# Top-64 frequency selection in two halves inside the spectra and synthesis stages, broadcast attention rows, and projection tiles between inverse steps

## Chip, core and metric

The kernel runs on one core of a Trainium2 chip. The metric is the time of one execution in microseconds of device time. Smaller is better.

## What is computed

Three residual parts follow one another. The first and the last are a mixture of experts on a layer-normalised input; the middle one is an attention in the frequency domain. Sizes: 16 batches, 1024 positions, 256 columns, 16 heads of 16 columns, 8 experts, 513 frequencies per head, of which 64 are chosen.

```python
x = L0_attn_query
x = x + 0.5 * _L0_ffn_ref(_layernorm(x, axis=-1), L0_ffn_gate_w, L0_ffn_expert_w)
x = x + _L0_attn_ref(_layernorm(x, axis=-1), L0_attn_Wq, L0_attn_bq, L0_attn_Wk, L0_attn_bk, L0_attn_Wv, L0_attn_bv, L0_attn_Wo, L0_attn_bo)
x = x + 0.5 * _L0_ffn_ref(_layernorm(x, axis=-1), L0_ffn_gate_w, L0_ffn_expert_w)
# _L0_attn_ref, cut:
q_freq = jnp.fft.rfft(q, axis=2)          # k, v alike
q_energy = jnp.abs(q_freq).mean(axis=-1)
_, idx = jax.lax.top_k(q_energy, k_top)   # 64 of 513, per batch and head
attn_score = (q_top.real * k_top_freq.real).sum(-1) / (D_HEAD ** 0.5 + eps)
attn = jax.nn.softmax(attn_score, axis=-1)[..., None]
src = (attn * v_top.real).astype(out_freq.dtype)
out_freq = out_freq.at[bi, hi, idx].set(src)   # elsewhere the mean of q_freq
out_time = jnp.fft.irfft(out_freq, n=L_q, axis=2)
return out @ Wo + bo
# _L0_ffn_ref, cut: every row goes through the one expert with the highest gate score
return x + jnp.einsum('bsef,bse->bsf', expert_out, onehot)
```

## The kernel before

Five stages follow one another, each a block of five instruction streams (PE, DVE, ACT, POOL, SP) that work through semaphores. A stage begins when every engine has ended the one before. The order of the work inside a stage is written out by hand, engine by engine; there is no planner.

1. `first_experts`: layer norm, gate, rows scattered to their expert's region in DRAM, expert products. The expert weights `w_expert` (128 x 2 x 2112 numbers) are brought into SBUF here and stay there to the end of the kernel.
2. `spectra_stage`: a loop over 16 batches b. POOL gathers the batch's rows. DVE takes the layer norm's statistics (`statistics`, `scales`, two batches ahead), and PE does a forward transform as 32 matmuls against a table (`dft`, L1073). DVE joins the two halves of that (`combine`, L1208, then `X_low`, L1219). PE projects to q, k and v (`project`, L167 to L169), and sums over each head's columns give an energy and a score for each frequency (`sums`, L1111). PE's order is project(b), dft(b+1), sums(b). The energies of a batch go to a DRAM array `es` (16 rows per batch). Frequencies 0 and 512 of all batches are done in one piece at the stage's end (36 small matmuls, four more for their sums, four small transfers).
3. `selection_stage`: two groups of 128 rows (a row is one batch and head) are loaded from `es`. DVE finds the top 64 of each row by eight turns of MAX8 (L1307) and MATCH_REPLACE8 (L1310), then a mask `outside`, and a softmax with one ACT exponential. `attn` and `outside` are written to DRAM.
4. `synthesis_stage`: a prologue and a loop over 16 batches, in groups of four (s = b % 4). SP loads the batch's residual rows `sy_x` (`load_x`, L1401, 1088 KB, three buffers) and its 16 rows of `attn` (`load_at`, L1406, 32 KB). PE spreads each of these rows over its head's 16 columns with two matmuls against a 0/1 table (`spread`, L1490). DVE multiplies that by the v spectrum (`attend`, L1709). PE multiplies by Wo in four units of four matmuls (`project`, L1512). ACT and DVE split the result in a high and a low part. PE does the inverse transform in four steps (`inverse(b, j)`, 14 matmuls each, L167 to L169 and L1569), and DVE adds it to the residual rows (`residual`, L1737, L1741). DVE then takes the best expert of each row (`choose`, L1747 to L1752). In the next iteration PE counts places (`rank`, L1576) and DVE makes the slots (`settle`, L1765). POOL scatters the batch's rows in eight indirect transfers (L1845). `load_x(b+2)` waits until the scatter that used its buffer has landed, and the next `load_at` stands behind it in SP's queue. Once per group, PE transposes `outside` (`prepare`) and builds that group's kernels (`kernels`, twelve to fourteen matmuls for each of two parts); SP copies their rows to staging tiles (`arrange`, eleven transfers per batch) and ACT rounds them (`place_rows`).
5. `last_experts`: SP loads 136 tiles of rows, PE transposes and multiplies them with `w_expert` (L1927), DVE adds and normalises, POOL writes them out in 136 indirect transfers (L1896).

## Time and profile before

| | |
|---|---|
| median of 3 runs | 1372.93 us (1367.82 to 1373.38) |
| the profiled execution, own time | 1371.9 us |
| its span, first to last instruction | 1370.1 us |
| mean granted TensorE clock | 0.91 of full |
| busy share of the span: PE, DVE, POOL, ACT | 83%, 57%, 40%, 29% |
| selection and its stage switches (about 771 to 820 us) | PE does nothing |
| synthesis, prologue and loop | about 820 to 1166 us |
| last experts | about 1176 to 1370 us |

The shares are means over the whole span. The table's last three rows show that the stages differ: PE is at work nearly all through the first two stages, stands still for the whole of the selection, and runs with gaps in the synthesis.

### The profile page before, as it was taken

The page shows a single profiled execution, that of the slowest core. Times are in us where ns is not written, and L with a number is a line of the kernel's source. Part 1 is how long each engine was busy: PE and PEld are TensorE (multiplying, and loading weights), DVE is VectorE, ACT ScalarE, POOL GpSimd, SP SyncE. Part 2 cuts the span into 40 slices and gives each one's busy share as a digit, 9 for nine tenths or more (in the row PEclk, how much of TensorE's full clock was granted, in tenths as well). Part 3 has the DMA queues.
Part 4 walks back from the last instruction along what each step waited for, and adds up shares of the span by engine and source line. Part 5 has one row for each costly group of instructions (what it writes and reads, how often), then busy time and mean ns, then how long its engine had stood idle before and what let it go on. Part 6 is the DMA issues. An engine that isn't in the chain of part 4 may idle for free. (4 is left out here: it accounts for less than half of the span.)

```text
span 1370.1 us, 18727 instructions
## 1 busy us (share of the span) xinstructions
PE 1135.7 (83%) x5677; PEld 908.0 (66%) x5677; DVE 774.1 (57%) x2674; ACT 396.1 (29%) x839; POOL 552.2 (40%) x556
## 2 busy tenths in 40 slices
PE   7999989798878999999999409698988995499982
PEld 6998878687665766767676203566676674388872
DVE  4656555545446566565654172356565666588771
ACT  2222322122225555555555201121211110122220
POOL 1655453340044443535330000044333446277776
PEclk9998999999899999999999755799998988699996
DMA  8645886799233232333320113436454455566661
GB/s 278 244 153 197 255 268 219 243 289 323 87 120 112 82 112 86 100 97 98 102 68 5 34 32 136 93 106 174 135 161 147 117 161 197 165 217 206 205 200 69
DMA packets 127144, 208.63 MB, mean 152 GB/s; under 512 B 22716, under 2 KB 98139, under 8 KB 126182
## 3 DMA queue, kind: packets, MB, share of 16 engines
q1 hardware_dynamic: 81924, 116.71, 28.3%
q0 software_dynamic: 24960, 70.29, 15.0%
q10 hardware_dynamic: 20162, 20.43, 4.3%
q8 instruction: 49, 0.80, 0.3%
q14 instruction: 49, 0.40, 0.1%
HBM read 106.98 MB, written 100.15 MB: 151 GB/s over the span
## 5 line engine op out<-in xcount | busy, mean ns | idle before, releaser
L1845 POOL DMA_INDIRECT by_expert<-sy_x,slot x128 | 124.6, 973 | 283.2 <-DVE slot L1765 248.5
L1044 POOL DMA_INDIRECT sp_x<-expert_rows,home x112 | 112.3, 1002 | 239.6 <-DVE sp_sd L437 136.3
L956 POOL DMA_INDIRECT by_expert<-ffn_x,slot x128 | 125.4, 980 | 129.6 <-DVE slot L844 95.0
L1896 POOL DMA_INDIRECT out_dram<-ffn_tile x136 | 132.3, 973 | 64.4 <-DVE ffn_tile L1966 37.6
L629 PE MATMUL ffn_psY<-w_expert,ffn_tT 128*128 x576 | 146.7, 400 | 7.2 <-DVE vspec L885 7.2
L1927 PE MATMUL ffn_psY<-w_expert,ffn_tT 128*128 x544 | 132.5, 388 | 10.1 <-ACT ffn_tT L1953 10.1
L629 PEld LDWEIGHTS ffn_psY<-w_expert,ffn_tT 128*128 128x128 f32 x576 | 108.6, 199 | 23.2 <-issue 7.6
L885 DVE SCALAR_TENSOR_TENSOR vspec<-ffn_psY,vspec 128x264 f32<-128x264 f32 x144 | 70.4, 491 | 87.3 <-PE ffn_psY L629 87.3
L1073 PE MATMUL sp_ps<-w_fwd,sp_sd 128*128 128x256 f32 x512 | 114.8, 383 | 5.8 <-PEq L118 5.8
L1927 PEld LDWEIGHTS ffn_psY<-w_expert,ffn_tT 128*128 128x128 f32 x544 | 100.5, 195 | 23.0 <-issue 11.6
L1073 PEld LDWEIGHTS sp_ps<-w_fwd,sp_sd 128*128 128x128 f32 x512 | 98.3, 192 | 20.2 <-issue 6.1
L167 PE MATMUL sy_ps<-sy_y_high,sy_cinv_high 128*128 128x264 f32 x256 | 85.8, 335 | 11.4 <-DVE sy_z_low L1723 7.2
L585 PEld LDWEIGHTS ffn_psB<-w_gate,vspec 128*128 128x128 f32 x512 | 90.6, 271 | 2.3 <-ACT vspec L703 1.6
L585 PE MATMUL ffn_psB<-w_gate,vspec 128*128 128x8 f32 x512 | 87.6, 308 | 1.4 <-DVE ffn_x L810 1.4
L719 ACT COPY ffn_tT<-ffn_psX 128x512 f32<-128x512 f32 x72 | 42.2, 586 | 133.0 <-PE ffn_psX L615 133.0
L167 PEld LDWEIGHTS sy_ps<-sy_y_high,sy_cinv_high 128*128 128x128 f32 x256 | 53.3, 208 | 40.7 <-issue 18.2
L1966 DVE SCALAR_TENSOR_TENSOR ffn_tile<-ffn_psY,ffn_rstd,ffn_tile 128x256 f32<-128x256 f32 x136 | 64.1, 473 | 27.3 <-PE ffn_psY L1927 26.8
L1512 PE MATMUL sy_ps<-w_Wo,sy_av 128*128 128x264 f32 x256 | 68.3, 414 | 13.1 <-DVE sy_y_low L1715 9.8
L1634 ACT CAST sy_y_high<-sy_ps 128x264 fp32r<-128x264 f32 x64 | 24.0, 378 | 189.5 <-PE sy_ps L1512 189.5
L168 PE MATMUL sy_ps<-sy_y_low,sy_cinv_high 128*128 128x264 f32 x256 | 77.9, 304 | 0.0
L169 PE MATMUL sy_ps<-sy_y_high,sy_cinv_low 128*128 128x264 f32 x256 | 77.9, 304 | 0.0
L167 PE MATMUL sp_ps<-sp_X_high,w_Wq_high 128*128 128x512 f32 x128 | 52.2, 407 | 24.8 <-DVE sp_X_low L1219 24.8
(298 smaller groups left out, 2332.9 us busy)
## 6 DMA issues: line engine op xcount, KB each, us to landing
vspec<-by_expert SPq DMA_DIRECT2D x144, 136.0 KB, 3.0
expert_rows<-vspec ACTq DMA_DIRECT2D x36, 544.0 KB, 4.1
ffn_tile<-by_expert SPq DMA_DIRECT2D x136, 136.0 KB, 2.5
x<-sp_x SPq DMA_DIRECT2D x32, 544.0 KB, 3.7
sy_x<-x SPq DMA_DIRECT2D x16, 1088.0 KB, 5.5
ffn_x<-L_attn_query_dram SPq DMA_DIRECT2D x32, 512.0 KB, 5.1
sy_kc_stage<-sy_kc_high SPq DMA_DIRECT2D x64, 64.0 KB
by_expert<-c_pad SPq DMA_DIRECT2D x3, 1088.0 KB
```

Source lines behind the costliest of these rows:

```text
L167: nc.tensor.matmul(out, a[0], b[0], start=start, stop=False)
L168: nc.tensor.matmul(out, a[0], b[1], start=False, stop=False)
L169: return nc.tensor.matmul(out, a[1], b[0], start=False, stop=stop)
L585: ins = nc.tensor.matmul(psB[:, (2 * j + h) * E:(2 * j + h + 1) * E], xT_s[h][:, k, j * P:(j + 1) * P], w["gate"][:, k * E:(k + 1) * E], s ...
L629: ins = nc.tensor.matmul(psY[s % 3][:, 0:DS], tT[h % 4][:, c, k, :], w["expert"][:, k, bass.ds(cols[h // 2][2 * (i % 2) + c], DS)], start= ...
L885: V.scalar_tensor_tensor(out=mine[:, 0:DS], in0=psY[s % 3][:, 0:DS], scalar=mine[:, RS:RS + 1], in1=mine[:, 0:DS], op0=ALU.mult, op1=ALU.a ...
L956: pool.indirect_dma_start(out=by_expert[b // HB], out_offset=bass.IndirectOffsetOnAxis(ap=slot[:, b * R + r:b * R + r + 1], axis=0), in_=x ...
L1044: pool.indirect_dma_start(out=x[u][:, r, :], out_offset=None, in_=results[2 * b // B], in_offset=bass.IndirectOffsetOnAxis(ap=home[:, at:a ...
L1073: ins = nc.tensor.matmul(ps[2 * k + odd][:, kind * 256:(kind + 1) * 256], sd[:, kind, j * D + k * P:j * D + (k + 1) * P], fwd[:, at:at + 2 ...
L1845: pool.indirect_dma_start(out=by_expert, out_offset=bass.IndirectOffsetOnAxis(ap=slot[:, b * R + r:b * R + r + 1], axis=0), in_=x[u][:, r, ...
L1896: pool.indirect_dma_start(out=dst, out_offset=bass.IndirectOffsetOnAxis(ap=mine[:, ID:ID + 1].bitcast(I32), axis=0), in_=mine[:, 0:D], in_ ...
L1927: ins = nc.tensor.matmul(psY[s % 6][:, 0:D], tT[h % 4][:, a, k, :], w["expert"][:, k, bass.ds(cols[h // 2][2 * (h % 2) + a], D)], start=(k ...
```

## The change

`selection_stage` goes. A class `Select` keeps the energy rows of both halves (batches 0 to 7, 8 to 15) in SBUF, filled by one SBUF-to-SBUF transfer per batch. The 22 DVE steps of a half come from a generator and are put between other work: those of half 0 at the ends of batches 8 to 14 of the spectra, those of half 1 in the synthesis (nine in the prologue, thirteen after `choose` of batches 0 to 3). For that, frequencies 0 and 512 are now done per half, after batch 7 and after batch 15. In the synthesis `spread` goes: `load_at` writes each `attn` row sixteen times, straight into the tile that `attend` multiplies in place. The four units of `project(b+1)`, `rank` and the kernels' work stand between the four steps of `inverse(b)`. The inverse table `cinv` is loaded and split in the spectra. `w_expert` is written to DRAM in the first stage and loaded again at the start of `last_experts`, for its room.

```diff
 # class Select, new
+    def fill(self, sp, b, energies):
+        own = self.rows[2 * b // B][H * b % P:H * b % P + H, :].rearrange("r (c n) -> r c n", c=2)
+        sp.dma_start(own[:, :, 1:NF - 1], energies[:, :, 1:NF - 1]).then_inc(self.filled[b % 2], 16)
...
+        for _ in range(KTOP // 8):
+            after(n)
+            n = self.mark(V.max(out=top, in_=energy))
+            yield
+            after(n)
+            n = self.mark(V.match_replace(out=energy, in_to_replace=top, in_values=energy, imm_value=-1.0))
+            yield
...
 # spectra_stage, PE
             for b in range(B):
                 project(b)
+                half = (b + 1) % HB == 0
+                if half:
+                    ends(b // HB)
+                    sums(b)
+                    ends_of_rows(b // HB)
                 if b + 1 < B:
+                    if half:
+                        pe.wait_ge(select.step, ENDS_MARK)
                     dft(b + 1)
-                sums(b)
+                if not half:
+                    sums(b)
...
 # spectra_stage, DVE
                 scores(b, 1)
+                if half:
+                    dve.wait_ge(cinv_ready, 1)
+                    ends(b // HB)
+                    place_ends(b // HB)
                 if b + 2 < B:
                     norm.statistics(dve, b + 2)
                     norm.scales(dve, b + 2)
+                if b == HB:
+                    first_half = select.steps(dve, 0)
+                if b >= HB:
+                    for _ in itertools.islice(first_half, 4 if b < 13 else 0 if b == 13 else 2):
+                        pass
...
 # synthesis_stage, SP
             def load_at(b):
                 if b >= 2:
-                    sp.wait_ge(S["spread_ready"], KB * (b - 1))
-                sp.dma_start(at[b % 2][:, :], attn[b * H:(b + 1) * H, 0:512]).then_inc(at_in[b % 2], 16)
+                    sp.wait_ge(S["y_in_psum"], 4 * (b - 1))
+                for m in range(KB):
+                    rows = attn[b * H + m * H // KB:b * H + (m + 1) * H // KB, 0:512]
+                    sp.dma_start(av[b % 2][:, m, :],
+                                 rows.unsqueeze(1).broadcast_to([H // KB, DH, 512])).then_inc(at_in[b % 2], 16)
...
 # synthesis_stage, PE
-            def spread(b, m):
...
-                nc.tensor.matmul(pa[:, :], indt[:, m * P:(m + 1) * P], at[b % 2][:, :], start=True,
-                                 stop=True).then_inc(S["spread_ready"], 1)
...
+                inverse(b, 0)
+                if b > 0 and s != 1:
+                    rank(b - 1)
+                if ahead:
+                    project(b + 1, 0)
+                if more and s == 2:
+                    kernels(g, 1, pk)
+                inverse(b, 1)
...
 # synthesis_stage, DVE
+            def attend(b):
+                dve.wait_ge(at_in[b % 2], 32 * (b // 2 + 1))
+                V.tensor_tensor(av[b % 2][:, :, :], av[b % 2][:, :, :], vspec[:, :, b * NF:b * NF + 512],
+                                ALU.mult).then_inc(S["av_ready"], 1)
...
+                if b < 4:
+                    select_more((4, 4, 3, 2)[b])
...
 # last_experts
+            pe.wait_ge(experts_in, 16 * E)
...
+            for e in range(E):
+                own = slice(e * DS, (e + 1) * DS)
+                act.dma_start(experts[:, :, own], expert_w[:, :, own]).then_inc(experts_in, 16)
```

The first place is PE in the spectra after batch 7: the last matmul of project(7), then what follows up to project(8). Before:

```order
L169 MATMUL sp_ps<-sp_X_high,w_Wv_low 128x512
L1073 MATMUL sp_ps<-w_fwd,sp_sd 128x256 x16
L1111 MATMUL sp_ps<-sp_sq,w_ind 16x512 x2
L1111 MATMUL sp_ps<-sp_qk,w_ind 16x512 x2
L167 MATMUL sp_ps<-sp_X_high,w_Wq_high 128x512
```

The same place in the changed kernel, from the end of the 36 small matmuls on (`sp_XE` holds frequencies 0 and 512):

```order
L169 MATMUL sp_ps<-sp_XE_high,w_Wv_low 128x16
L1110 MATMUL sp_ps<-sp_sq,w_ind 16x512 x2
L1110 MATMUL sp_ps<-sp_qk,w_ind 16x512 x2
L1130 MATMUL sp_ps<-w_rank,sp_cinv 128x1 x8
L1072 MATMUL sp_ps<-w_fwd,sp_sd 128x256 x16
L167 MATMUL sp_ps<-sp_X_high,w_Wq_high 128x512
```

The forward transform of batch 8 now stands behind the sums and the end frequencies of batch 7; before, it stood ahead of the sums.

The second place is DVE in the spectra at the end of batch 8, between the layer norm's last step for batch 10 and `combine` of batch 9. After the change:

```order
L427 TENSOR_TENSOR sp_rstd<-sp_r,sp_tmp 128x8
L1359 MAX sel_top<-sel_row 128x8
L1362 MATCH_REPLACE sel_row<-sel_top,sel_row 128x513
L1359 MAX sel_top<-sel_row 128x8
L1362 MATCH_REPLACE sel_row<-sel_top,sel_row 128x513
L1230 TENSOR_TENSOR sp_X<-sp_even,sp_ps 128x256
```

Four selection steps came in between; before, L427 was followed directly by `combine` (there L1208).

The third place is PE in an iteration of the synthesis loop, at the end of one inverse step. Before, a spread matmul followed it:

```order
L1569 MATMUL sy_ps<-sy_z_rows,sy_kc_rows 128x264
L1490 MATMUL sy_ps<-sy_at,sy_indt 128x512
L167 MATMUL sy_ps<-sy_y_high,sy_cinv_high 128x264
```

After, at the end of the third inverse step of an iteration with s = 1:

```order
L169 MATMUL sy_ps<-sy_y_high,cinv_low 128x264
L1625 MATMUL sy_ps<-sy_z_rows,sy_kc_rows 128x264
L1548 MATMUL sy_ps<-w_Wo,sy_av 128x264 x2
L1634 MATMUL sy_ps<-sy_chosen,w_before 128x64
L1636 MATMUL sy_ps<-sy_chosen,w_ones 128x56
```

No spread matmul is left. One unit of the next batch's projection (L1548) stands behind the inverse step, and in this one iteration of four the rank of the batch before (L1634, L1636) stands behind that; with another s it stands behind the first inverse step. The projection's sixteen matmuls stood together behind the fourth inverse step before.

## Rows read from the trace of the kernel before

**Rows 1.** Windows, the synthesis loop: us, busy time of each engine, granted clock, DMA share, GB/s.

```profile
870.00:1153.00 283.00, 253.11 (x1417) 193.12 (x1415) 173.53 (x460) 48.84 (x120) 113.89 (x117) 0.92 0.49 145
```

**Rows 2.** Timeline of PE, end of spectra: start, duration, instruction, [idle before].

```profile
759.03 0.39 PE L169 MATMUL sp_ps<-sp_X_high,w_Wv_low 128*128 128x512 f32 x1
...
760.72 1.88 PE L1111 MATMUL sp_ps<-sp_sq,w_ind 128*16 128x512 f32 x4 [1.30 <-ACT sp_sq L1165]
...
764.24 0.28 PE L167 MATMUL sp_ps<-sp_XE_high,w_Wq_high 128*128 128x32 f32 x1
...
768.41 0.37 PE L169 MATMUL sp_ps<-sp_XE_high,w_Wv_low 128*128 128x32 f32 x1
```

**Rows 3.** Timeline of DVE, start of the selection.

```profile
786.38 1.29 DVE L1307 MAX8 sel_top<-sel_row 128x8 f32<-128x513 f32 x2 [15.38 <-DMA sel_row<-energy_score]
```

**Rows 4.** Groups by line, selection: count | busy, mean ns | idle before.

```profile
L1307 DVE MAX8 sel_top<-sel_row 128x8 f32<-128x513 f32 x16 | 10.2, 680 | 15.4 <-DMA sel_row<-energy_score 15.4
```

**Rows 5.** Timeline of DVE and PE, one batch of the spectra.

```profile
596.67 2.70 DVE L413 BATCH_NORM_STATS2 sp_stats<-sp_x 128x6 f32<-128x256 f32 x8
...
605.02 0.42 DVE L1208 TENSOR_TENSOR sp_X<-sp_even,sp_ps 128x256 f32<-128x256 f32 x1 [3.48 <-ACT sp_even L1142]
...
597.24 7.07 PE L1073 MATMUL sp_ps<-w_fwd,sp_sd 128*128 128x256 f32 x32
...
609.47 0.50 PE L167 MATMUL sp_ps<-sp_X_high,w_Wq_high 128*128 128x512 f32 x1 [1.63 <-DVE sp_X_low L1219]
```

**Rows 6.** Timeline of the synthesis prologue, PE, SP and ACT.

```profile
821.90 1.03 PE L1496 MATMUL sy_ps<-sy_at_last,sy_indt 16*128 16x16 f32 x4 [51.14 <-DMA sy_indt<-c_indt]
...
843.82 0.69 PE L167 MATMUL sy_ps<-sy_cinv_high,sy_outT_high 128*64 128x512 f32 x1
...
861.04 1.20 SPq L1433 DMA_DIRECT2D sy_kc_stage<-sy_kc_high  x2
...
866.55 1.14 ACT L1648 CAST sy_kc_rows<-sy_kc_stage 100x512 fp32r<-100x512 f32 x2 [9.87 <-DMA sy_kc_stage<-sy_kc_low]
...
870.35 0.79 PE L167 MATMUL sy_ps<-sy_y_high,sy_cinv_high 128*128 128x264 f32 x1
```

**Rows 7.** Timeline of DVE: the first and the last of 16 `choose`.

```profile
889.40 0.23 DVE L1752 TENSOR_TENSOR sy_chosen<-w_rank,sy_code 128x64 f16<-128x64 f32 x1
...
1150.87 0.23 DVE L1752 TENSOR_TENSOR sy_chosen<-w_rank,sy_code 128x64 f16<-128x64 f32 x1
```

**Rows 8.** Groups by line, 870 to 1153 us.

```profile
L1741 DVE TENSOR_TENSOR sy_x<-sy_x,sy_ps 128x264 f32<-128x264 f32 x128 | 49.2, 425 | 18.5 <-PE sy_ps L1569 17.0
L1737 DVE TENSOR_TENSOR sy_x<-sy_x,sy_ps 128x528 f32<-128x528 f32 x64 | 45.0, 702 | 25.8 <-PE sy_ps L1569 24.6
...
L1490 PE MATMUL sy_ps<-sy_at,sy_indt 16*128 16x512 f32 x56 | 36.0, 725 | 11.7 <-DMA sy_at<-attn 11.7
```

**Rows 9.** Timeline of POOL, SP and PE around one late row of `attn`.

```profile
934.14 0.97 POOL L1845 DMA_INDIRECT by_expert<-sy_x,slot  x1 [12.94 <-DVE slot L1765]
...
945.54 0.39 SPq L1401 DMA_DIRECT2D sy_x<-x  x1
945.98 0.46 SPq L1406 DMA_DIRECT2D sy_at<-attn  x1
...
951.66 1.54 PE L1490 MATMUL sy_ps<-sy_at,sy_indt 16*128 16x512 f32 x2 [3.31 <-DMA sy_at<-attn]
```

**Rows 10.** Windows, two iterations of the loop, columns as in rows 1.

```profile
943.00:965.00 22.00, 18.31 (x86) 14.15 (x85) 10.84 (x31) 2.88 (x8) 8.75 (x9) 0.77 0.65 196
...
1005.00:1018.00 13.00, 13.00 (x85) 10.49 (x83) 10.47 (x31) 2.48 (x6) 6.81 (x7) 1.00 0.53 140
```

**Rows 11.** DMA queue 1 (packets, MB, share of 16 engines), and one issue's landing.

```profile
q1 hardware_dynamic: 81924, 116.71, 28.3%
...
vspec<-L_ffn_expert_w_dram SPq DMA_DIRECT2D x1, 2048.0 KB, 13.3
```

**Rows 12.** Timeline of PE, first expert product of the last stage.

```profile
1186.48 3.78 PE L1927 MATMUL ffn_psY<-w_expert,ffn_tT 128*128 x8 [4.01 <-ACT ffn_tT L1953]
```

More of the change, by code:

```diff
@@ new lines, in last_rows, with weights @@
+            def last_rows(g):
+                pe.wait_ge(S["avn_ready"], g + 1)
+                for m in range(KB):
+                    ins = nc.tensor.matmul(pa[0:GS, 0:DS], avn[:, m, :], w["Wo"][:, m, :], start=(m == 0), stop=(m == KB - 1))
+                ins.then_inc(S["last_in_psum"], 1)
+            def weights(g, bank):
+                pe.wait_ge(S["cind_ready"], g + 1)
+                for m in range(KB):
+                    ins = nc.tensor.matmul(bank[:, 0:DS], cind[:, m, :, :, :].rearrange("p s c h -> p (s c h)"),
@@ new lines, in kernels @@
+            def kernels(g, par, bank):
+                if par == 0:
+                    pe.wait_ge(S["z_ready"], g + 1)
+                elif g > 0:
+                    pe.wait_ge(S["kc_ready"], 2 * g + 1)
+                for c in range(2):
+                    nyq = par == 0 and c == 0
+                    out = bank[c * RG:(c + 1) * RG, :]
+                    for qt in range(2):
+                        i = 2 * par + qt
+                        cols = slice(i * 512, (i + 1) * 512)
+                        if c == 0:
+                            ins = split_product(nc, out, [v[:, i, :] for v in outT_s], [v[:, cols] for v in cinv_s],
+                                                qt == 0, qt == 1 and not nyq)
+                        else:
+                            ins = nc.tensor.matmul(out, outT[:, i, :], sinv[:, cols], start=(qt == 0), stop=(qt == 1))
+                    if nyq:
+                        ins = nc.tensor.matmul(bank[0:RG, :], outT_nyq[:, :], cnyq[:, :], start=False, stop=True)
+                ins.then_inc(S["kc_in_psum"], 1)
@@ L1594, in _ @@
-            pe.wait_ge(S["kc_ready"], 2)
+            kernels(0, 0, po[2])
+            kernels(0, 1, po[3])
+            for i in range(4):
+                project(0, i)
             for b in range(B):
-                g, s = b // GS, b % GS
-                if b + 1 < B:
-                    project(b + 1)
+                s, g = b % GS, b // GS + 1
+                more, ahead = g < G, b + 1 < B
                 inverse(b, 0)
-                if b > 0:
+                if b > 0 and s != 1:
@@ L1614, in _ @@
-                inverse(b, 2)
-                if b + 2 < B:
-                    spread(b + 2, 1)
+                if ahead:
+                    project(b + 1, 0)
+                if more and s == 2:
+                    kernels(g, 1, pk)
+                inverse(b, 1)
+                if ahead:
+                    project(b + 1, 1)
+                if more and s == 0:
+                    out_rows(g)
+                if more and s == 1:
+                    out_rows_kept(g)
+                    weights(g, pk)
+                    last_rows(g)
@@ L1617, in _ @@
+                inverse(b, 2)
+                if more and s == 0:
+                    last_frequency(g)
+                if ahead:
+                    project(b + 1, 2)
+                if s == 1:
+                    rank(b - 1)
+                if ahead:
+                    project(b + 1, 3)
+                if more and s == 1:
+                    kernels(g, 0, pk)
                 inverse(b, 3)
@@ L1813, in _ @@
+            attend(0)
+            select_more(2)
+            kernels_low(0, 0, po[2])
+            kernels_low(0, 1, po[3])
+            attend(1)
             spread_means(1)
-            kernels_low(0)
+            for i in range(4):
+                low_y(0, i)
+            select_more(5)
             for b in range(B):
-                g, s = b // GS, b % GS
-                if b + 1 < B:
-                    low_y(b + 1)
+                s, g = b % GS, b // GS + 1
+                more, ahead = g < G, b + 1 < B
@@ L1828, in _ @@
                 residual(b, 1)
+                if ahead:
+                    low_y(b + 1, 1)
                 if b + 2 < B:
-                    attend(b + 2, 0)
-                residual(b, 2)
-                if b + 2 < B:
-                    attend(b + 2, 1)
+                    attend(b + 2)
+                if more and s == 0:
+                    out_rows_low(g)
+                if more and s == 1:
+                    weights_low(g, pk)
+                residual(b, 2)
+                if more and s == 0:
+                    attend_last(g)
@@ L1834, in _ @@
+                if ahead:
+                    low_y(b + 1, 2)
+                if s == 1:
+                    settle(b - 1)
+                if ahead:
+                    low_y(b + 1, 3)
+                if more and s == 1:
+                    kernels_low(g, 0, pk)
                 residual(b, 3)
                 choose(b)
+                if g + 1 < G and s == 3:
+                    spread_means(g + 1)
+                if b < 4:
+                    select_more((4, 4, 3, 2)[b])
             settle(B - 1)
```

665 lines of the change are left out of this document (324 added, 341 removed).

## Prediction

> **What bounds the kernel now.** I read the shares of the engines first, then windows by stage, then the idle entries of PE in each. PE is the busiest engine in every stage but two. From the end of the last projection of the spectra, 759.03 + 0.39 = 759.42 us [rows 2], the work runs strictly one after another: sums, end frequencies, a switch of stages, and a selection on DVE alone, which itself waits 15.38 us for its rows [rows 3]. PE's first matmul of the synthesis comes after 51.14 us of idleness, and its first inverse step only at 870.35, since the prologue builds tables, kernels and staged rows in a chain [rows 6]. So 870.35 − 759.42 = **110.9 us** lie between the last projection and the first inverse step, and hardly any of the big matmuls run in them. In the loop PE is busy 253.11 of 283 us at a clock of 0.92 [rows 1]: it is the bound, with gaps. The gaps' largest single cause is the row of `attn`: its 56 spread matmuls cost 36.0 us and stand 11.7 us idle for their DMA [rows 8]. An undisturbed iteration takes 13 us with PE busy throughout at full clock; one with a late row takes 22 at 0.77 [rows 10].
>
> The profiled execution took 1371.9 us, 1.0 below the median of the three runs; the sum is made against 1371.9.
>
> **A. The join after batch 7.** Before, dft(8) followed project(7) at once, and project came 609.47 − 597.24 = 12.2 us after dft began [rows 5]. Now PE does the 36 small matmuls first: 768.78 − 764.24 = 4.5 us; the sums, 764.24 − 760.72 = 3.5; then eight tiny matmuls behind a few DVE products and a DVE copy, which I take at 1.5 by the pitch of the small ones, 4.5/36 = 0.125 [rows 2]. That is 9.5 us until dft(8) may start, and DVE's statistics for batch 9 stand behind the same copy. From the start of the statistics to the next project it is 609.47 − 596.67 = 12.8 us [rows 5]. So project(8) comes 9.5 + 12.8 = 22.3 us after project(7) rather than 12.2: +10.1. PE stands idle for some 12.8 − 7.1 = 5.7 us of it, and idle time lowers the granted clock: the 22 us iteration has 3.3 us of idleness [rows 9] and loses about as much again beyond it [rows 10]. I add 2: **+12**, between 8 (chain overlaps better) and 18 (the clock costs as much as the idleness).
>
> **B. From the last projection to the first inverse step.** What stays: 9.5 as in A; landing of the last energies and one switch of stages, for which the trace has no single row. Before, 15.38 us [rows 3] held two landings and a switch; bounds 2.5 and 7.7 (half), I take 4.5. Then the tables: PE's first matmul to have data was a small load; now 512 KB of rows and 1 MB of table must land before the kernels. Queue 1 moved 116.71 MB in 28.3% of 16 × 1370 engine-us [rows 11], 301 GB/s over sixteen engines: 1.57 MB take 5.2, and with about 2 for the landing 7.5. Kernels to the first staged kernel row: 861.04 − 843.82 = 17.2, less 3.5 for the five staged rows that stood ahead in SP's queue and now go earlier: 13.7. Staging: 866.55 − 861.04 = 5.5. Rounding to the first inverse step: 870.35 − 866.55 = 3.8, of which 2 stay since the projection is done earlier [rows 6]. Sum 42.7 against 110.9: **−68**, between −74 and −60. Nine selection steps of 0.68 us [rows 4] stand in DVE's prologue; they lie beside the table loads and the kernels, and without that cover would cost 6.
>
> **C. The loop.** From 870.35 to the last `choose` at 1150.87 it is 280.5 us [rows 6, 7]. The spread takes 36.0 + 11.7 = 47.7 with it [rows 8]: 232.8 if nothing replaces it. What replaces it is a transfer of 512 KB per batch, 1.7 us at 301 GB/s [rows 11]. It stands in the same place as before: SP issues it behind `load_x`, which waits for the scatter. In [rows 9] scatter to `load_x` is 945.54 − 934.14 = 11.4, 0.44 more to the row's issue, 951.66 − 945.98 = 5.7 until it landed behind the 1088 KB of `load_x`; now 5.7 + 1.7 = 7.4. Then `attend` (two of the 702 ns form: 1.4), two residuals (702 + 2 × 425 ns: 1.55 each) and two `low_y` (0.43 each) [rows 8], and `choose`, rank and `settle`, some dozen instructions of 0.23 [rows 7], 2.8. That round of 11.4 + 0.4 + 7.4 + 1.4 + 3.1 + 0.9 + 2.8 = 27.4 spans two iterations: no iteration below 13.7. PE's own work is 232.8/15.5 = 15, so three in four iterations hide the transfer. Where s = 1 the rank stands two steps later, about 5 us, and the round becomes some 33, 16.5 for each of two: about 2 too long, four times, and about as much again for the clock, +16 by doubling. The thirteen selection steps in the loop (13 × 0.68 = 8.8) delay `settle` and the next residuals; I take 3 of it on the path (0 to 8.8). 232.8 + 16 + 3 = **252, so −28.5**. Bounds: 232.8, and 280.5 if what replaces the spread is as late as it was.
>
> On the transfer the rows speak only by the rate of a whole queue. The Trainium skill, "DMA: Bandwidth & Descriptors", section on why a DMA increments its semaphore by 16, says that a transfer is spread over the largest number of engines up to 16 that divides the slowest dimension of both sides. The source here has eight rows outermost, so eight engines would carry it; no run of before shows such a transfer. The rule makes a rival, R2 below.
>
> **D. Expert weights.** 2.16 MB are loaded at the start of the last stage, beside the tile loads. The only row of such a size is 2048 KB in 13.3 us [rows 11]; at 301 GB/s it would be 7.2. The first product stood at 1186.48 [rows 12], about 10 us after the stage's first transfers. So between 0 and +7 with the tile loads sharing the engines: **+4**. **E.** Writing the weights out in the first stage and loading `cinv` in the second run beside PE's work: **+1**, 0 to 4.
>
> **Selection in the spectra.** Four steps per batch, 4 × 0.68 = 2.7 us [rows 4], plus two small loads of match values, stand where DVE is idle 3.48 us before `combine` [rows 5]: 0. If the cover were gone, 3 us in each of five batches, +15. The thing to watch is that `combine` is on the chain to X_low and project.
>
> **Sum.** 12 − 68 − 28.5 + 4 + 1 = −79.5: 1371.9 − 79.5 = **1292 us**.
>
> **Rivals.** *R1: the loop stays as it was.* The broadcast rows land as late as the spread ended, PE stalls and the clock falls with it, as in the 0.77 iteration [rows 10]. For it: the transfer is sixteen times larger and still behind the scatter. Against: the spread's PE time is gone in any case. Loop 280.5: 1292 + 28.5 = **1320**. Chance 0.18. *R2: eight engines carry the broadcast.* Then it takes 3.5 us, not 1.7; the round is 29.2, and 14.6 per iteration is at PE's own 15, so that each s = 1 round is 1.8 longer and each small delay shows: about +9, **1301**. Chance 0.12. *R3: the loop is PE-bound,* 232.8: **1273**. Against: one `attn` row in four is structurally late. Chance 0.1. *R4: the selection's steps are not covered* in the spectra, +15: **1307**. Against: 3.48 of idle time. Chance 0.05. *R5, slower than before:* the sixteenfold rows take so long that each round is paid in full. The loop would have to last 252 + 79.5 = 331.5, 21.4 an iteration, a round of 42.8: the landing would have to be 22.8 us and not 7.4. Nothing of 512 KB comes near it in the rows; 2048 KB took 13.3 [rows 11]. Chance 0.03, **1376**.
>
> **How the numbers follow.** The forecast has 0.52. R2 and R4 lie inside its own range of 1278 to 1308; R3 and R1 lie at the ends of the wider one, to which A's and B's bounds are added: **1270 to 1322**, which leaves out the slower rival and half of what lies beyond R1 and R3. A change of 0.5%, 7 us, is about what a measurement of this kernel can tell from none. Faster 0.95, the same 0.02, slower 0.03.
>
> **What would show it.** A: in the spectra after batch 7, PE idle for 5 to 6 us before project(8), with a clock below 1 after it. B: PE's idle time before its first synthesis matmul near 5 us, first inverse step 40 to 46 us after the last projection. C: no L1490; iterations of 15 to 16 us; PE's idle entries released by `attend` only where s = 2. D: the first product waiting for a DMA, not ACT. Selection: the idle time before `combine` close to 0 in batches 9 to 13, with the project's wait unchanged. The prediction is wrong if PE's waits for `attend` come in each iteration, or if POOL's or SP's queue, not PE, sets the loop.

## The result, and the profile after

The changed kernel takes **1331.79 us** (median of four runs, 1327.24 to 1336.7) against 1373.16 for the kernel before in the same session: the ratio is 0.9706, 95% interval 0.9663 to 0.975. It is faster, by half of what was forecast (1292, range 1270 to 1322).

The profiled execution, the slowest of the four, has a span of 1334.9 us, 35.2 less than that of before. These rows of its timeline mark the ends of the stages: the first transform of the spectra, the last matmul of the last projection, the first inverse step, the last `choose`, the first expert product of the last stage.

```profile
397.54 2.90 PE L1072 MATMUL sp_ps<-w_fwd,sp_sd 128*128 128x256 f32 x6 [5.74 <-PEq L118]
...
791.47 0.39 PE L169 MATMUL sp_ps<-sp_X_high,w_Wv_low 128*128 128x512 f32 x1
...
834.61 0.36 PE L167 MATMUL sy_ps<-sy_y_high,cinv_high 128*128 128x264 f32 x1 [2.27 <-ACT sy_z_rows L1708]
...
1111.78 0.22 DVE L1830 TENSOR_TENSOR sy_chosen<-w_rank,sy_code 128x64 f16<-128x64 f32 x1
...
1151.81 1.49 PE L2025 MATMUL ffn_psY<-ffn_experts,ffn_tT 128*128 x3
```

With the same marks of before [rows 2, 6, 7] and its first transform, 385.8 us after the start, the span falls into five pieces:

| piece, us | before | after | measured | forecast |
|---|---|---|---|---|
| start to the first transform | 385.8 | 397.5 | +11.7 | E: about 0 to +1 |
| spectra, to the end of the last projection | 373.6 | 394.3 | +20.7 | A: +12, selection: 0, E: rest of +1 |
| last projection to first inverse step | 110.9 | 42.8 | −68.1 | B: −68 |
| loop, first inverse step to last `choose` | 280.5 | 277.2 | **−3.3** | C: **−28.5** |
| last `choose` to the end | 219.2 | 223.1 | +3.9 | D: +4 |
| span | 1370.1 | 1334.9 | −35.2 | −79.5 |

B and D came out as forecast. The gap of 44 us is the loop (25), the first stage (11) and the spectra (8). The marks within B are the first matmul of the synthesis, the first one of the kernels, the first staged kernel row and its rounding:

```profile
805.38 0.66 PE L1560 MATMUL sy_ps<-w_ident,sel_outside 64*128 64x64 f32 x4 [2.49 <-PEq L118]
...
815.17 0.66 PE L167 MATMUL sy_ps<-cinv_high,sy_outT_high 128*64 128x512 f32 x1 [2.80 <-DMA sy_cnyq<-c_cnyq]
...
827.52 2.46 SPq L1496 DMA_DIRECT2D sy_kc_stage<-sy_kc_high  x4
...
833.01 1.14 ACT L1707 CAST sy_kc_rows<-sy_kc_stage 100x512 fp32r<-100x512 f32 x2 [0.26 <-DMA sy_kc_stage<-sy_kc_low]
```

The loop as a window, with the columns of [rows 1], shows PE 27.6 us less busy than there, and hardly a shorter loop: the work went, the time stayed, and the granted clock (third column from the end) fell from 0.92 to 0.90.

```profile
835.00:1112.00 277.00, 225.52 (x1387) 190.63 (x1385) 176.35 (x469) 52.25 (x129) 114.13 (x116) 0.90 0.57 175
```

Where it stayed is in the lists of waits over the loop (who waited for whom, us in total, times, longest), first DVE's, then PE's:

```profile
DVE sy_av L1779 <- DMA sy_av<-attn: 54.0, 10, 13.1
...
PE sy_ps L167 <- DVE sy_y_low L1785: 34.7, 7, 7.9
```

The 11.7 us that PE waited for the small rows [rows 8] have become 54.0 us in which DVE waits for the large ones, at the head of `attend`, and PE waits 34.7 us for the `low_y` behind it on DVE. DVE waits 5.5 to 13.1 us for the rows of each even batch from 2 to 14 and at most 1.2 for those of an odd one; the 13.1 belong to batch 6, whose rows stand in SP's queue behind the store of the second half. One late row, on SP, DVE and PE:

```profile
953.27 0.38 SPq L1458 DMA_DIRECT2D sy_x<-x  x1
953.69 1.30 SPq L1465 DMA_DIRECT2D sy_av<-attn  x2
...
964.28 1.23 DVE L1779 TENSOR_TENSOR sy_av<-sy_av,vspec 128x1024 f32<-128x1024 f32 x1 [6.02 <-DMA sy_av<-attn]
...
967.65 0.59 PE L167 MATMUL sy_ps<-sy_y_high,cinv_high 128*128 128x264 f32 x1 [5.06 <-DVE sy_y_low L1785]
```

From the issue of the rows to `attend` it is 964.28 − 953.69 = 10.6 us; the prediction had 7.4. In the six rounds with a load of residual rows directly ahead in which DVE waited over 1 us it is 9.9 to 10.8. In the one at 840.40, with none directly ahead, it is 6.1 (8.2 in that of batch 6), and while the transfer at 840.40 has the engines nearly to itself the windows give a DMA share (last but one column) below one half:

```profile
841.50:842.50 1.00, 1.00 (x10) 0.93 (x8) 0.00 (x0) 0.00 (x0) 0.00 (x0) 1.00 0.40 119
842.50:843.50 1.00, 1.00 (x8) 0.89 (x7) 0.00 (x0) 0.08 (x1) 0.00 (x0) 1.00 0.49 132
```

The round that the prediction added up can be followed from scatter to scatter, here over batches 4, 6 and 8, with the `attend` that precedes the last of them:

```profile
941.83 0.97 POOL L1942 DMA_INDIRECT by_expert<-sy_x,slot  x1 [22.98 <-DVE slot L1843]
...
972.82 0.97 POOL L1942 DMA_INDIRECT by_expert<-sy_x,slot  x1 [10.77 <-DVE slot L1843]
...
994.87 1.23 DVE L1779 TENSOR_TENSOR sy_av<-sy_av,vspec 128x1024 f32<-128x1024 f32 x1 [6.20 <-DMA sy_av<-attn]
...
1015.28 0.97 POOL L1942 DMA_INDIRECT by_expert<-sy_x,slot  x1 [18.34 <-DVE slot L1843]
```

The first round takes 31.0 us: 11.4 from the scatter to `load_x`, 0.4 to the rows' issue, 10.6 to `attend` and 8.5 to the next scatter. The second takes 42.5. The rank of batch 8 stands in an iteration with s = 1, and from `attend` to the scatter it is 20.4. The two kinds alternate: 31.0, 42.5, 31.0 and 40.5 from batch 4 to batch 12, which is 18.1 us per batch.

In the spectra, transforms of the changed kernel begin 23.3 to 23.4 us apart, as before (a period, named here by the batch whose transform begins it), but for three places: the first three periods (25.8, 25.9, 25.1 against 22.9, 25.1, 23.3), batch 7 (37.2 against 23.3) and batch 13 (25.2). The four selection steps at the end of a batch run during the next transform: the periods of batches 9 to 12, with those of batches 8 to 11, are 23.3 to 23.4, so here the steps cost nothing. Those of batch 12 run in batch 13's. At batch 7 the timeline shows the join:

```profile
598.57 1.89 PE L1110 MATMUL sp_ps<-sp_sq,w_ind 128*16 128x512 f32 x2 [1.14 <-ACT sp_sq L1178]
...
602.72 1.95 PE L1130 MATMUL sp_ps<-w_rank,sp_cinv 128*128 128x1 f32 x16
...
604.92 1.62 PE L1072 MATMUL sp_ps<-w_fwd,sp_sd 128*128 128x256 f32 x3 [0.26 <-DVE sel_row L1346]
...
616.75 0.50 PE L167 MATMUL sp_ps<-sp_X_high,w_Wq_high 128*128 128x512 f32 x1 [2.97 <-DVE sp_X_low L1241]
```

Project(7) ended at 591.3, so dft(8) starts 13.6 us later (forecast 9.5; the granted clock was 0.74 from 592 to 605 us, and the sums waited for their squares), and project(8) 25.4 us later (22.3): +13.9 for the period, within A's bounds.

The other two places go largely with the granted clock. The spectra of e11_all below are the same instructions, and there the first period is 22.9 and that of batch 13 is 23.6. The windows of the first period and of batch 13, in the changed kernel and then in e11_all:

```profile
397.50:423.30 25.80, 22.79 (x81) 18.33 (x82) 14.71 (x32) 10.05 (x18) 12.16 (x13) 0.82 0.44 144
721.30:746.50 25.20, 23.38 (x89) 16.84 (x88) 16.37 (x55) 12.64 (x27) 8.33 (x8) 0.93 0.22 72
...
387.10:410.00 22.90, 19.87 (x80) 16.22 (x81) 14.69 (x32) 10.05 (x18) 10.99 (x11) 0.93 0.47 156
709.60:733.20 23.60, 21.78 (x89) 15.70 (x88) 16.32 (x55) 12.64 (x27) 8.29 (x8) 1.00 0.23 76
```

The exponential of the first half, for which ACT changes its table and back, comes after batch 13's period:

```profile
759.08 1.28 ACT L1387 ACT_TABLE_LOAD   x1
...
770.61 1.28 ACT L1178 ACT_TABLE_LOAD   x1
```

Of these loads the first is in a period of 23.3 us, the second behind the last transform, from which it is 22.1 us to the end of the last projection, against 22.0 before.

### The profile page after: what moved, and what is told of

Its sections match the earlier page's. It is cut to its first block and busy times, and to the rows that moved or that the text cites. A ratio compares the mean times of both kernels' runs of the same rounds, so it can differ in the third digit from the quotient of the medians.

```text
span 1334.9 us, 18706 instructions
## 1 busy us (share of the span) xinstructions
PE 1117.6 (84%) x5697; PEld 914.9 (69%) x5697; DVE 775.5 (58%) x2685; ACT 400.4 (30%) x844; POOL 554.1 (42%) x556
## 5 line engine op out<-in xcount | busy, mean ns | idle before, releaser
L2025 PE MATMUL ffn_psY<-ffn_experts,ffn_tT 128*128 x544 | 131.5, 386 | 6.0 <-ACT ffn_tT L2055 6.0
L167 PE MATMUL sy_ps<-sy_y_high,cinv_high 128*128 128x264 f32 x256 | 87.7, 343 | 38.1 <-DVE sy_y_low L1785 34.7
L1072 PEld LDWEIGHTS sp_ps<-w_fwd,sp_sd 128*128 128x128 f32 x512 | 100.4, 197 | 21.4 <-issue 6.1
L2025 PEld LDWEIGHTS ffn_psY<-ffn_experts,ffn_tT 128*128 128x128 f32 x544 | 100.0, 194 | 18.2 <-issue 7.0
L167 PEld LDWEIGHTS sy_ps<-sy_y_high,cinv_high 128*128 128x128 f32 x256 | 53.0, 207 | 48.3 <-DVE sy_y_low L1785 36.1
L632 PE MATMUL ffn_psY<-w_expert,sel_outside 128*128 x288 | 78.0, 418 | 7.2 <-DVE vspec L888 7.2
L168 PE MATMUL sy_ps<-sy_y_low,cinv_high 128*128 128x264 f32 x256 | 77.2, 301 | 0.0
L169 PE MATMUL sy_ps<-sy_y_high,cinv_low 128*128 128x264 f32 x256 | 76.9, 301 | 0.0
L167 PE MATMUL sp_ps<-sp_X_high,w_Wq_high 128*128 128x512 f32 x128 | 53.4, 417 | 27.1 <-DVE sp_X_low L1241 27.1
L1548 PE MATMUL sy_ps<-w_Wo,sy_av 128*128 128x264 f32 x256 | 74.3, 425 | 1.4 <-DVE sy_y_low L1785 1.4
L577 PE MATMUL ffn_psT<-w_ident,ffn_x 128*128 128x128 f32 x256 | 53.3, 378 | 25.4 <-DMA ffn_x<-L_attn_query_dram 20.7
L2009 PE MATMUL ffn_psX<-w_ident,ffn_tile 128*128 128x128 f32 x272 | 42.3, 280 | 36.6 <-DMA ffn_tile<-by_expert 31.5
```

Source lines behind the costliest of these rows:

```text
L167: nc.tensor.matmul(out, a[0], b[0], start=start, stop=False)
L168: nc.tensor.matmul(out, a[0], b[1], start=False, stop=False)
L169: return nc.tensor.matmul(out, a[1], b[0], start=False, stop=stop)
L632: ins = nc.tensor.matmul(psY[s % 3][:, 0:DS], tT[h % 4][:, c, k, :], w["expert"][:, k, bass.ds(cols[h // 2][2 * (i % 2) + c], DS)], start= ...
L1072: ins = nc.tensor.matmul(ps[2 * k + odd][:, kind * 256:(kind + 1) * 256], sd[:, kind, j * D + k * P:j * D + (k + 1) * P], fwd[:, at:at + 2 ...
L1548: ins = nc.tensor.matmul(py[n % 2][:, 0:DS], av[b % 2][:, m, lo:lo + 255:2], w["Wo"][:, m, :], start=(m == 0), stop=(m == KB - 1))
```

## Experiments

All eleven are variants of the changed kernel. "Loop" is the first inverse step to the last `choose` (277.2 in the changed kernel), "waits" DVE's idle time ahead of `attend` (54.0). Three theories of the loop were tried: Q, the rows are late by their place in SP's queue; H, they are carried by eight engines instead of sixteen; O, the lateness is dear because of DVE's order; against them P, that PE and POOL hold the loop in any case. Each loop figure is from one profile; e5_moved, whose loop has the same instructions as the changed kernel's, measured 276.9.

**e1_plain.** The same number of bytes from 128 rows of another array, which leaves the attention weights out.

```diff
-                    rows = attn[b * H + m * H // KB:b * H + (m + 1) * H // KB, 0:512]
-                    sp.dma_start(av[b % 2][:, m, :],
-                                 rows.unsqueeze(1).broadcast_to([H // KB, DH, 512])).then_inc(at_in[b % 2], 16)
+                    sp.dma_start(av[b % 2][:, m, :], seq[b][:, m, 0:512]).then_inc(at_in[b % 2], 16)
```

> The two loads of attention rows per batch take 128 rows of the residual array instead of eight rows sixteen times each: same bytes, same 2 KB pieces, same place in the queue, but 128 rows outermost on both sides. The attention weights are left out of the product so. In the changed kernel the loop (first inverse step to last choose) took 277.2 us, and from issue to attend it took 8.2 to 10.8 us where a load of residual rows stood ahead, 6.1 without one; the DMA share was 0.4 to 0.5 while such a load ran alone. Theory H (eight of sixteen engines carry it): share near 1 while it runs alone, 4 to 4.5 us without a load ahead, 8 to 9 with one, loop 8 to 15 us shorter. Theory Q (it is late because of its place behind the scatter and the load of residual rows): the same within 3 us.

1312.25 us, ratio to before 0.9567 (0.9504 to 0.963). Loop 255.8, 21.4 shorter. In its groups by line:

```profile
L1777 DVE TENSOR_TENSOR sy_av<-sy_av,vspec 128x1024 f32<-128x1024 f32 x16 | 19.5, 1220 | 36.3 <-DMA sy_av<-x 36.3
```

Issue to `attend` is 4.3 to 4.6 us in the two late rounds without a load directly ahead, 6.9 to 8.0 with one. The same stretch after the issue (832.87 here) as in the windows of the changed kernel above:

```profile
834.00:835.00 1.00, 1.00 (x11) 1.00 (x10) 0.00 (x0) 0.00 (x0) 0.00 (x0) 1.00 0.75 188
835.00:836.00 1.00, 1.00 (x9) 0.84 (x8) 0.00 (x0) 0.00 (x0) 0.00 (x0) 1.00 1.01 344
```

The DMA share is 0.75 and 1.01 instead of 0.40 and 0.49. That speaks for H, with a larger gain in the loop than H expected; but the array was another one too.

**e6_eight.** So the same array and the same 128 rows were read with eight rows outermost.

```diff
...
+                    rows = seq[b][:, m, 0:512].rearrange("(d h) n -> h d n", h=H // KB)
+                    sp.dma_start(av[b % 2][:, m, :], rows).then_inc(at_in[b % 2], 16)
```

> As e1_plain, with the same 128 rows of the residual array and the same bytes, but taken in an order that has eight rows outermost at the source (the attention weights are left out again). e1_plain had a loop of 255.8 us and 36.3 us of waits ahead of attend. Theory H (the number of engines follows the outermost size): the loop and the waits return to those of the changed kernel, 273 to 280 and about 54. Rival (reading each of eight rows sixteen times is what is slow, by the memory and not by the engines): as e1_plain, 253 to 259.

1329.65 us, 0.9714 (0.9656 to 0.9771). Loop 274.7:

```profile
L1778 DVE TENSOR_TENSOR sy_av<-sy_av,vspec 128x1024 f32<-128x1024 f32 x16 | 19.6, 1223 | 54.5 <-DMA sy_av<-x 54.5
```

Back to the changed kernel in loop and waits (8.9 to 10.5 us with a load ahead, 6.0 to 6.2 without). Reading the same row sixteen times is not what is slow; the order of the rows, eight of them outermost, is.

**e9_twice.** The cure with the real data: `attn` holds each row twice, so that sixteen rows stand outermost.

```diff
-        sp.dma_start(self.attn[g * P:(g + 1) * P, :], self.prob[:, :]).then_inc(self.stored, 16)
+        sp.dma_start(self.attn[2 * g * P:2 * (g + 1) * P, :].rearrange("(p c) n -> p c n", c=2),
+                     self.prob[:, :].unsqueeze(1).broadcast_to([P, 2, NF])).then_inc(self.stored, 16)
...
-                                 rows.unsqueeze(1).broadcast_to([H // KB, DH, 512])).then_inc(at_in[b % 2], 16)
+                                 rows.unsqueeze(1).broadcast_to([H, DH // 2, 512])).then_inc(at_in[b % 2], 16)
```

> Each row of attention weights is written twice to DRAM, one copy behind the other, and each load takes sixteen rows eight times each instead of eight rows sixteen times: the same bytes land in the same tile, with the attention weights in place. Theory H: sixteen engines carry it, and the loop and the waits of DVE ahead of attend come out as with e1_plain's 128 rows: loop 253 to 260 (277.2 in the changed kernel), waits 33 to 40 us (54.0), the kernel 17 to 22 us below the changed one's 1332. Rival (what counts is that e1_plain read 128 different rows): loop 272 or more, as in e6_eight.

1315.09 us, 0.959 (0.9508 to 0.9672). Loop 260.3, waits 40.3: both a little over the expected range, far from the rival's 272. H holds.

**e2_ahead.** The load of attention rows goes ahead of the load of residual rows in SP's queue.

```diff
...
                 if b + 2 < B:
-                    load_at(b + 2)
                     arrange(b + 2)
+                if b + 3 < B:
+                    load_at(b + 3)
                 if b > 0 and b + 2 < B:
                     load_x(b + 2)
```

> The load of batch b+3's attention rows is issued ahead of the load of batch b+2's residual rows instead of behind it, so it waits for the projection of batch b+1 alone and no longer for a scatter. Theory Q: the idle time of DVE ahead of attend (54.0 us in the loop of the changed kernel) falls below 10 us, the loop from 277.2 to about 245, the kernel by about 30 us. Theory O (DVE's order makes the wait dear, not the landing): as far as the rows land early, the same. Theory P (the loop is held by PE and by POOL's scatters, the rows' wait only fills time that another wait would take): the loop stays within 5 us of 277 and the idle time goes to another releaser.

1313.57 us, 0.9564 (0.9507 to 0.9621). Loop 260.7, waits 16.5. Q holds for the rows: most of their lateness is gone. But the loop gained 16.5, not 32. What PE waits for instead, in its list over 835 to 1090 us:

```profile
PE sy_ps L1637 <- DVE sy_last_low L1805: 13.4, 3, 8.2
PE sy_ps L1577 <- DMA sy_at_last<-attn: 12.4, 1, 12.4
```

The first is the weights at the start of a group, which wait until the group before is staged; the second is the last frequency of the second half, which waits for that half's store. Both pass through SP behind a wait for a scatter. The `choose` of batches 4, 5 and 9 come 28.5, 24.0 and 28.4 us after those before them, the others 8 to 19.

**e3_attend_last.** `attend(b+2)` after `choose(b)` on DVE, the loads as they were.

```diff
-                if b + 2 < B:
-                    attend(b + 2)
                 if more and s == 0:
                     out_rows_low(g)
...
                 residual(b, 3)
                 choose(b)
+                if b + 2 < B:
+                    attend(b + 2)
```

> On DVE, attend of batch b+2 stands after choose of batch b instead of between its second and third residual; the loads are as they were. Theory O: low_y and residual no longer wait behind it, PE's 34.7 us of idle time ahead of inverse steps falls below 15, the loop to 255 to 262. Theory Q: the rows are as late as before and the next projection waits for them instead: the loop 268 to 277.

1321.18 us, 0.9626 (0.9566 to 0.9685). Loop 268.6, just inside Q's range (268 to 277) and longer than O's. PE's wait for `low_y` is gone, and the next projection waits for `attend` instead:

```profile
PE sy_ps L1548 <- DVE sy_av L1779: 17.2, 14, 3.2
```

DVE's order made the lateness dearer, by some 9 us; it did not make it.

**e4_no_load.** No attention rows for batches 2 to 15; `attend` is an instruction of the same form on the v spectrum alone.

```diff
                 if b + 2 < B:
-                    load_at(b + 2)
                     arrange(b + 2)
...
-                dve.wait_ge(at_in[b % 2], 32 * (b // 2 + 1))
...
+                if b < 2:
+                    dve.wait_ge(at_in[b], 32)
+                else:
+                    dve.wait_ge(S["y_in_psum"], 4 * (b - 1))
...
```

> The attention rows of batches 2 to 15 are not loaded, and attend is an instruction of the same form and size on the v spectrum alone (the attention weights are left out). This is the floor of the loop without any wait for those rows. My forecast took 232.8 us for it by subtracting the spread matmuls and their waits from 280.5. If the mixing of projection units costs PE nothing: 230 to 240. Theory P: over 260.

1295.51 us, 0.9436 (0.9382 to 0.949). Loop 243.0, against 230 to 240 expected and over 260 for P. PE still waits 8.8 us once for the second half's one frequency and 5.8 us for the weights at two group starts, so 243.0 is no floor of the work itself; it is also from the slowest of five executions. P falls.

**e8_unmixed.** On e4_no_load, the four projection units together behind the fourth inverse step (ACT's and DVE's halves of it likewise).

```diff
...
                 inverse(b, 3)
+                for i in range(4 if ahead else 0):
+                    project(b + 1, i)
```

> As e4_no_load (no attention rows loaded, attention weights left out; loop 243.0), with the four units of the projection together behind the fourth inverse step, on all three engines. If mixing gains by itself: the units wait for their two accumulator banks, about 1.4 us for each of three units per batch, loop 243 + 16 x 4 = 300 at most; if ACT and DVE split each unit fast enough, 245 to 255.

1309.02 us, 0.9546 (0.949 to 0.9601). Loop 254.2: mixing gains 11 us, as PE waits 14.0 us for `low_y` in fifteen places without it.

**e7_order.** e2_ahead, the staging of batch b+3 ahead of the attention rows, and the second half's selection one batch sooner.

```diff
...
+                if b + 3 < B and (b + 3) % GS != 0:
+                    arrange(b + 3)
+                if b + 3 < B:
+                    load_at(b + 3)
                 if b > 0 and b + 2 < B:
                     load_x(b + 2)
+                if b + 3 < B and (b + 3) % GS == 0:
+                    arrange(b + 3)
...
-                if b < 4:
-                    select_more((4, 4, 3, 2)[b])
+                if b < 3:
+                    select_more((6, 5, 2)[b])
```

> The loads of attention rows ahead of the residual rows as in e2_ahead (loop 260.7); the eleven staging transfers of batch b+3 too, except at the start of a group; and the second half's selection ends one batch sooner (six, five and two steps after batches 0 to 2), so that its store is issued a batch sooner. Theory Q, carried on: what was left in e2_ahead is SP's queue, in which staging and the second half's store stand behind the wait for a scatter, and which held up the iterations of batches 4, 5 and 9 (28.5, 24.0, 28.4 us between two chooses): loop 240 to 248. Rival: these iterations are held by POOL's scatters themselves; then they move to other batches and the loop stays above 255.

1319.68 us, 0.9641 (0.9586 to 0.9696). Loop 261.3, not Q's 240 to 248. By its numbers the rival came true: the loop stayed above 255, and the long iterations moved. Batch 4 fell from 28.5 to 20.6 and batch 9 from 28.4 to 19.0, as Q had it, but batches 3, 7 and 11 rose from about 11.7 to 16.7, 18.3 and 18.6, and the waits to 42.3. Another reading than the rival's is that eleven staging transfers, some 7 us of issuing, now stood ahead of the rows; e11_all, with the rows first, decides between the two.

**e10_twice_ahead.** The edits of e9_twice and e2_ahead together, as shown there.

> e9_twice with the load ahead of the residual rows, as in e2_ahead (loop 260.7, waits 16.5 us). If the engines and the place in the queue are two causes of one lateness, the gains do not add: what e2_ahead left is held by staging and the second half's store, so loop 252 to 260, waits below 10 us. If they are separate: 240.

1309.85 us, 0.9556 (0.9473 to 0.9638). Loop 252.7, waits 5.9: as expected of two causes of one lateness, engines and queue, the gains (16.9 and 16.5 alone, 24.5 together) do not add, and the group starts remain.

**e5_moved.** Two placements outside the loop: the copy of the expert weights (shown), and the load of `cinv` and its split, at batches 3 and 4 of the spectra.

```diff
-            sp.wait_ge(experts.placed, 2 * E)
-            sp.dma_start(expert_w, w["expert"][:, :, :]).then_inc(experts.kept, 16)
             done = NQ
...
+            sp.wait_ge(experts.placed, 2 * E)
+            sp.dma_start(expert_w, w["expert"][:, :, :]).then_inc(experts.kept, 16)
             for q in range(NQ):
                 sp.wait_ge(stored[q], 16 * quad_uses(q))
...
```

> Two placements of the changed kernel are moved. The copy of the expert weights to DRAM is issued after the first stage's last tile loads instead of in the middle of them; and the inverse table is loaded after batch 0 of the spectra and split at batches 3 and 4 instead of at batch 0. Theory: the copy, 2.16 MB on the same engines as the loads of query rows, made the first stage 390 to 397 us long against 385.8 in the kernel before; and the split stands in the chain of the first batches, whose periods were 25.8, 25.9 and 25.1 against 22.9, 25.1 and 23.3. Then the first stage falls to 384 to 388, the three periods to those of before, the kernel by 10 to 15 us from the changed one. Rival: the first stage is longer because its scratch tiles share storage with later ones; then it stays at 390 or more.

1328.32 us, 0.9698 (0.9649 to 0.9747). The kernel is 3.5 us below the changed one, not 10 to 15. The first stage fell to 388.8. Ten profiles of kernels with the copy in the middle give 390.2 to 398.6, mean 394.6; the two with it behind (this and e11_all) 388.8 and 387.1. PE's waits for query rows in the first stage, first of the changed kernel:

```profile
PE ffn_psT L577 <- DMA ffn_x<-L_attn_query_dram: 20.7, 5, 7.3
```

and of this one:

```profile
PE ffn_psT L577 <- DMA ffn_x<-L_attn_query_dram: 13.4, 4, 6.4
```

In the ten with the copy in the middle these waits are 15.0 to 21.5 us, in e11_all 14.4. By the means the copy's place costs some 6 to 7 us. The inverse table is another matter: the first three periods fell to 22.9, 25.1 and 23.3, but those of batches 5 and 6 rose to 27.1 and 25.1, and the spectra stayed at 394.6. Moving the split gained nothing. Nor is 5.5 us its price where it stood: in e11_all, which leaves it there, the first three periods are 22.9, 25.8 and 23.3, 0.7 more than before.

**e11_all.** e9_twice, the copy behind, the second half sooner, and SP's queue in this order:

```diff
+                if b + 3 < B:
+                    load_at(b + 3)
+                if b + 3 < B and (b + 3) % GS != 0:
+                    arrange(b + 3)
                 if b > 0 and b + 2 < B:
                     load_x(b + 2)
+                if b + 3 < B and (b + 3) % GS == 0:
+                    arrange(b + 3)
```

> e9_twice, and in SP's queue first the attention rows of batch b+3, then its staging transfers (not at the start of a group), then the residual rows of batch b+2; the second half's selection one batch sooner; the expert weights' copy behind the first stage's last tile loads as in e5_moved. In e7_order, with the staging first, the rows were late again (42.3 us of waits, loop 261.3) because eleven transfers stood ahead of them. Theory Q: loop 235 to 246, waits below 15 us, first stage 386 to 390; the kernel 1285 to 1295. Rival: the iterations are held by the scatters, then the loop stays at 255 or more.

**1281.92 us**, 0.9368 (0.9276 to 0.9459): the fastest of all, with the whole computation in it. Loop 233.2, shorter than Q expected and far from the rival's 255; waits 9.3, first stage 387.1. Its loop as a window:

```profile
820.00:1054.00 234.00, 211.67 (x1388) 177.84 (x1388) 177.00 (x469) 53.59 (x132) 114.55 (x115) 0.98 0.68 210
```

PE is busy 211.67 of 234 us at a clock of 0.98 (225.52 of 277 at 0.90 in the changed kernel): the clock came back with the shorter waits.

## Why the prediction was wrong

**C is the step that failed**, where it said that the rows would take 7.4 us from issue to landing, so that "three in four iterations hide the transfer". The reading of the mechanism held (the round over scatter, `load_x`, rows and `attend`), and R1, which it gave 0.18, is what came: the loop nearly as long as before. Two terms of the round were too small: the landing, 9.9 to 10.8 us and not 7.4, and the delay where s = 1, which the prediction put at about 5. From `attend` to the scatter it had 8.2, or 13.2 with that delay; measured are 8.5, and 20.4 and 16.7. So the rounds came to 31.0 and 40.5 to 42.5 instead of 27.4 and 33, or 18.1 us per batch instead of 15.1, and each even batch's rows were late. The runs set a price on the rate and on the queue; why the delay at s = 1 is so long was not tested by itself.

First, the rate. The 1.7 us added for 512 KB came from the mean rate of a queue over sixteen engines. From issue to `attend` it took 9.9 to 10.8 us behind a load in the changed kernel, and 6.9 to 8.7 with 128 or sixteen rows outermost (e1_plain, e9_twice): the 7.4 was right for a transfer that this kernel did not have. R2 named it, with a price of 9 us; it measured 17 (277.2 − 260.3 in e9_twice) to 21 (e1_plain). The Trainium skill, "DMA: Bandwidth & Descriptors", section on why a DMA increments its semaphore by 16, has the rule that the number of engines is the largest up to 16 that divides the outermost size of both sides; e6_eight against e1_plain, and a share of 0.40 to 0.49 while such a transfer ran nearly alone, against 0.75 and 1.01 in e1_plain, agree with it. R2's price was too small because it added 1.8 us to a round that it thought to fit in three iterations of four. In a round that is already at its limit a longer landing lengthens each pass. The clock's price was too small as well: [rows 10], which A and C read as about as much lost again as the idle time, has PE busy 18.31 us for 86 matmuls instead of 13.00 for 85, which is 5.3 for 3.7 of idleness.

Second, the round's length. Even with sixteen engines the waits stayed at 36 to 40 us and the loop 13 to 17 over the 243.0 of e4_no_load. The prediction took the queue order as harmless where the round of 27.4 fitted twice PE's own 15; but the wait for the scatter, staging, the second half's store and the rows all stand in SP's one queue. With that order changed, and the store a batch sooner, the loop fell to 233.2 with everything in it, next to the 232.8 that C had as its lower bound. That the two agree so closely is partly chance, since the clock was 0.98 there and 0.92 in the loop that C subtracted from. But the work that C subtracted was really gone: what kept the time was waits, and the lower clock that went with them.

**E was mis-sized**: +1 for writing out the expert weights and bringing in `cinv`, taken as hidden by PE's work. The copy stands amid loads that PE was already waiting for; about 7 (e5_moved). Whether by its place in SP's queue or by its share of the engines was not separated. That the first stage measured +11.7 in this one execution is partly its spread of 390 to 399 between executions. The first three periods of the spectra, with the split of `cinv` in them (1.90 us on ACT, 2.29 on DVE), are 5.5 longer than before in the changed kernel, 4.1 in e3_attend_last and e7_order and 0.7 in e11_all, which has a granted clock of 0.93 in the first of them where the changed kernel has 0.82. PE stood idle for 5.7 us just ahead of it in both; why the clock differed was not settled, and so the price of the split is not.

**A** was 13.9 against 12, within its bounds, but its sign did not come: PE stood idle for 2.97 us before project(8) and not 5 to 6, and the start of dft(8) was 4.1 us later than forecast. **Selection in the spectra**: in the periods of batches 9 to 12 the DVE steps cost 0, as forecast, and in that of batch 13 it is 0.2 where the clock was 1.00 (23.6 in e11_all against 23.4 before). In e3_attend_last, e7_order and e11_all batch 9's period is 24.6 to 24.7, and batch 8's, which has no steps, 24.3 to 25.0; no run explains these two. **B**: 42.8 against 42.7. Its terms held to within 2.3 us and the misses cancelled: 13.5 to the first matmul of the synthesis (14.0), 9.8 for the tables (7.5, where its own 5.2 and 2 make 7.2), 12.4 for the kernels (13.7), 5.5 for staging (5.5), 1.6 for rounding (2). **D**: +3.9 against +4, and the first product's tiles did wait for the weights (5.04 us, released by their DMA). The slower rival needed a landing of 22.8 us; the longest was 10.8.

## What to carry to other kernels

Before a transfer takes over what matmuls did, work out what carries it: the outermost size of both sides, what stands ahead of it in its queue, and what waits behind its consumer. If the consumer was just in time before, a transfer that is some us longer can give back nearly the whole gain, as the waits move to the next engine.

When work leaves the bound engine and the stage does not get shorter, run the stage without the replacement's wait once (e4_no_load). It tells whether the gain is there to be had.

In a stage with one issuing queue, order it by who is needed soonest; each wait in it delays all that follows. Tried in this sequence, the order was worth at least as much as the data path: 260.3 to 233.2, with the second half's earlier store, against 277.2 to 260.3.

## What was not expected of the hardware

A transfer of the same 512 KB to the same 128 partitions took, from issue to `attend`, 4.3 to 4.9 us with 128 or 16 rows outermost at its source and 6.0 to 6.2 with 8 (8.2 once), both without a load directly ahead. Repeating each row costs little beside that: the loop was 4.5 us longer in e9_twice, which repeats each eight times, than in e1_plain, and 2.5 longer in the changed kernel than in e6_eight. Idle time on PE mostly went with a lower clock: the loop's was 0.90 with 51 us of idleness and 0.98 with 22. But its sum does not settle the clock, which was 0.92 with 28 us in the loop before and 0.95 with 41 in e9_twice.
